# Routing bookkeeping between the images and the expert blocks: dump rows written one image earlier, block limits loaded ahead, three counting products

## The chip, the cores and the metric

The kernel runs on one core of a Trainium2 chip. The metric is the device time of one execution in microseconds. The engines are PE (TensorE), DVE (VectorE), ACT (ScalarE), POOL (GpSimd) and SP (SyncE, which here only issues DMAs and waits).

## The reference, cut to what matters

16 images, each 256 tokens of 256 features after a token-mixing layer, get a class token in front, pass a gated recurrence over the sequence, and then a mixture of experts with one shared and eight routed experts, two of which each token uses:

```python
h = h + attn(layernorm(h))            # recurrence over 257 tokens
xf = layernorm(h)
shared = gelu(xf @ Wfc_s + bfc_s) @ Wproj_s + bproj_s
topk_p, topk_i = top_k(softmax(xf @ Wr), 2)     # then normalised
for e in range(8):
    routed += (gelu(xf @ Wfc[e] + bfc[e]) @ Wproj[e] + bproj[e]) * gate[:, e:e+1]
h = h + shared + routed
```

Each of the 4097 different rows (16 x 256 tokens, and the class row, which is the same for all images) goes to exactly two experts, so the kernel computes the routed part only for the rows that an expert gets.

## The kernel before, in words

**Images.** The kernel goes through steps t = 0 to 18. In step t PE, ACT, DVE and POOL work on up to four images at once: image t is projected, image t - 1 is mixed and goes through the gates, image t - 2 is normalised for the experts, and image t - 3 goes through the router and the shared expert. Steps 4 to 15 are a loop of pairs; steps 0 to 3 and 16 to 18 are written out by hand. The order of the work on each engine is a list of calls written by hand (`step` and the calls around it), and semaphores tie the engines together.

**Routing.** Each expert has a list in the DRAM tensor `v_rows`, and `run` holds, for each, the row behind its last one. For image n, DVE takes the two best experts of each token (`best`, `second`) and writes the mask `rmask` (128 tokens x 2 tiles x 8 experts, L1935). PE counts: `ranks` (L868 to L876) gives for each token how many tokens before it chose the same expert (`ps_rank`) and the image's total per expert (`ps_tot`), with three products of 8 columns at L871 and two at L874. DVE adds `run` (L1950, L1951), picks the slots (`slots_out`, L1963 to L1972), and POOL scatters the rows of `v` into the lists with four indirect DMAs (`rows_out`, L517). The class row is routed behind image 13's step (`cls_route`, `cls_logits`) and uses the same mask and `ps_tot`.

**Dump rows.** The lists are read in blocks of 256 rows. Rows behind a list's end must carry an output row that does no harm, so the second block of each list is filled with `tail_rows` in step 2 (`seconds`, L393), and behind the end of each list 256 more are written once all images are counted: DVE casts `run` into `ends_i` behind image 15 (L1954), and SP, in `experts_sync`, loads each end (L429) and writes 256 dump rows from there (L430), eight times, then waits for all eight, for the class row's scatters and for the images' scatters, and loads the first block of list 0 into R (`load_rows(0, 0)`, L424). Behind that it stores image 15 (L356).

**Blocks.** DVE works out from `run` how many blocks each expert gets and writes `bounds` (L2198 to L2210), the limits of the blocks. Each expert has a loop over its blocks on each engine. For a block, PE transposes R (L1226), ACT makes the high part xh (L1559), DVE the low part xl (L2231), and PE runs the first layer (L739) and the second (L755), each in three products of high and low parts. PE and ACT load all eight limits into registers ahead of the first expert (`experts`, L1258 to L1261); on PE this stands behind the transposes of block 0, on ACT behind `high_x(0)`. POOL adds the results to `out` with indirect DMAs (L700).

**SP's queue in the last steps** is: store of image 12 (step 16), of image 13 (step 17), of image 14 (step 18), each waiting for DVE's sum (L1984), and then `experts_sync`.

**POOL's** also holds `next_low_second` (L503, two subtractions that make the low part of the second layer's weights) between the steps, and `rows_out(18, 0)`, image 15's scatters, as its last item of the images.

Of the kernel before, what the change touches and what calls it, by code (L numbers as in the profile page):

```python
# [22 lines left out]
def vit_tower(nc, x, cls_tok, w_proj, bias_t, mask_t, out_w, ln_g, ln_b, w_in, w_r, w_i,  # L23
# [3 lines left out]
    ALU, ACT, AX = mybir.AluOpType, mybir.ActivationFunctionType, mybir.AxisListType  # L27
# [37 lines left out]
    with ctx:  # L65
        memory = ctx

        def sb(name, shape, dt=F32):
            return memory.enter_context(nc.sbuf_tensor(name, shape, dt))
# [49 lines left out]
        ridx = sb("ridx", [P, 2, LT])  # L119
        rone = [sb(f"rone{i}", [P, LT, NE]) for i in range(2)]  # L120
        rmax = [sb(f"rmax{i}", [P, LT]) for i in range(2)]
        rmask = sb("rmask", [P, LT, NE], F32R)
        ones_r = sb("ones_r", [P, P], F32R)
        before_r = sb("before_r", [P, P], F32R)
        rdif = sb("rdif", [P, LT])
# [101 lines left out]
        ps_ri = ps("ps_ri", [P, 2, L])  # L227
        ps_ip = ps("ps_ip", [P, FT, L])
        ps_lg = ps_h[:, 0, 0:2 * LT * NE].rearrange("p (t e) -> p t e", e=2 * NE)
        ps_rank = ps_h[:, 0, 64:64 + LT * NE].rearrange("p (t e) -> p t e", e=NE)  # L230
        ps_tot = ps_h[:, 0, 128:128 + NE]

        fc_loop = [ps_proj[:, 0, :], ps_proj[:, 2, :]]
        proj_flat = ps_proj[:].rearrange("p h n -> p (h n)")
# [123 lines left out]
        def mixer_sync(sp):  # L358
            def load_x(n, par):

                after(sp, proj_ready, LT * (n - 1))
                sp.dma_start(X[par][0:C, :], x[n]).then_inc(x_loaded[par], 16)

            rows = "(t p) m -> p t m"
            sp.dma_start(c_row[:], cls_tok).then_inc(cls_loaded, 16)
            sp.dma_start(wproj[:], w_proj).then_inc(proj_loaded, 16)
            load_x(0, 0)
            with nc.allow_non_contiguous_dma(reason="256 values as columns"):
                for i, src in enumerate((b_r, b_i, log_a, b_in)):
                    sp.dma_start(col_raw[:, i], src.rearrange("(t p) -> p t", p=P)  # L370
                                 ).then_inc(prep_loaded, 16)
            for dst, src in ((mask_sb, mask_t), (ewT, bias_t)):
                sp.dma_start(dst[:], src.rearrange(rows, p=P)).then_inc(prep_loaded, 16)
            for dst, src in zip(gates_raw, GATE_W):
                sp.dma_start(dst, src.rearrange(rows, p=P)).then_inc(gate_w_loaded, 16)
            load_x(1, 1)
            for dst, src in ((wout_sb, w_out), (outw_sb, out_w)):
                sp.dma_start(dst[:], src.rearrange(rows, p=P)).then_inc(w_loaded, 16)
            sp.dma_start(route_sb[:], w_route.rearrange(rows, p=P)).then_inc(w_loaded, 16)
            for dst, src in ((lng_bc, ln_g), (bout_bc, b_out)):  # L380
                sp.dma_start(dst[:], src.rearrange("(a m) -> a m", a=1).to_broadcast([P, M])
                             ).then_inc(w_loaded, 16)
            sp.dma_start(lnb_bc[:], ln_b.rearrange("(a m) -> a m", a=1).to_broadcast([P, M])
                         ).then_inc(lnb_loaded, 16)

            def x_in(t, par):
                if live(t):
                    load_x(t, par)

            def seconds(t, par):  # L390
                sp.wait_ge(lines, 2)
                for e in range(NE):
                    sp.dma_start(v_rows[e * LIST + BLK:e * LIST + 2 * BLK, :]  # L393
                                 .rearrange("(p a) m -> p a m", a=2), tail_rows[:]
                                 ).then_inc(seconds_stored, 16)

            def base_out(t, par):
                if live(t - 4):
                    store_base(sp, t - 4)

            def step(t, par):
                x_in(t, par)
                base_out(t, par)

            x_in(2, 0)
            seconds(2, 0)
            x_in(3, 1)
            base_out(3, 1)
            with sp.Fori(PEEL // 2, NIMG // 2) as pair:
                step(pair * 2, 0)  # L410
                step(pair * 2 + 1, 1)
            base_out(16, 0)
            base_out(17, 1)
            base_out(18, 0)

        def experts_sync(sp):
# [7 lines left out]
                sp.dma_start(R[:], rows(source)).then_inc(rows_loaded, 16)  # L424


            sp.wait_ge(ends_ready, 1)
            for e in range(NE):
                end = sp.value_load(ends_i[0:1, e:e + 1], min_val=e * LIST, max_val=e * LIST + TOK)  # L429
                sp.dma_start(v_rows[bass.ds(end, BLK), :].rearrange("(p a) m -> p a m", a=2),  # L430
                             tail_rows[:]).then_inc(tails_stored, 16)
            sp.wait_ge(tails_stored, 16 * NE)
            sp.wait_ge(cls_scattered, 32)
            for i in range(2):
                sp.wait_ge(scattered[i], 16 * 2 * LT * (NIMG // 2))
# [84 lines left out]
        def mixer_pool(pool):  # L520
# [77 lines left out]
            def rows_out(t, par):  # L598
                if live(t - 3):
                    n = t - 3  # L600
                    if isinstance(n, int) and n == 0:
                        pool.wait_ge(seconds_stored, 16 * NE)
                    pool_wait(pool, slots_ready, n + 1)
                    for k in range(2):
                        for lt in range(LT):
                            scatter(pool, V[1 - par][:, lt, :], slots[1 - par][:, k, lt:lt + 1],
                                    scattered[1 - par])
# [150 lines left out]
                    last.then_inc(y_ps, 1)  # L758

        LAG = 3  # L760

        def mixer_tensor(pe):
            def columns(row, dst, copies):
# [102 lines left out]
            def ranks(n):  # L866

                pe.wait_ge(mask_done, n + 1)  # L868
                for lt in range(LT):
                    for k in range(lt + 1):  # L870
                        pe.matmul(ps_rank[:, lt, :], (before_r if k == lt else ones_r)[:],  # L871
                                  rmask[:, k, :], start=(k == 0), stop=(k == lt))
                for k in range(LT):
                    last = pe.matmul(ps_tot, ones_r[:], rmask[:, k, :], start=(k == 0),  # L874
                                     stop=(k == LT - 1))
                last.then_inc(rank_ready, 1)  # L876

            def transpose_y(n):
                if isinstance(n, int) and n == 0:
# [340 lines left out]
        def experts_tensor(pe):  # L1220
# [26 lines left out]
            for j in range(HT):  # L1247
                for q, (g, w) in enumerate(((GH, W2H), (GH, W2L), (GL, W2H))):
                    last = pe.matmul(cls_y[0:2, :], g[:, j, BLK:WIDE], w[0][:, j, :],
                                     start=(j == 0 and q == 0), stop=(j == HT - 1 and q == 2))  # L1250
            last.then_inc(y_ps, 2)
            transpose_rows(0)
            pe.wait_ge(b_done, FT * NIMG)
            experts(pe, block)

        def experts(eng, block, start=None, finish=None):

            eng.wait_ge(bounds_ready, 1)  # L1258
            limits = [0] + [eng.value_load(bounds[0:1, g:g + 1], min_val=g * MIN_BLKS,
                                           max_val=MAX_BLK - (NE - g) * MIN_BLKS)  # L1260
                            for g in range(1, NE + 1)]  # L1261
            for g in range(1, NE + 1):
                if start:
                    start(g, g % 2, g // 2)
                with eng.Fori(limits[g - 1], limits[g]) as b:
                    block(b, g % 2, g)
                if finish:
                    finish(g, g % 2)
# [287 lines left out]
        def experts_scalar(act):  # L1556
            def high_x(b):
                act.wait_ge(pt_ready, b + 1)
                act.copy(XH[0][:, :, 0:BLK], ps_t[:]).then_inc(xh_ready, 1)  # L1559

            def start(g, i, nth):

                act.wait_ge(biases_loaded[i], nth * 32 + 32)

            def block(b, i, g):
                for j in range(HT):
                    gelu(act, b + NIMG, i, j, fc_after)
                    if j:
                        high_g(act, b + NIMG, j - 1)
                high_g(act, b + NIMG, HT - 1)  # L1570
                high_x(b + 1)

            high_x(0)
            experts(act, block, start)


        def low_g(dve, b, j, width=BLK):
# [4 lines left out]
        def mixer_vector(dve):  # L1582
# [52 lines left out]
            def constants():  # L1635
# [14 lines left out]
                dve.wait_ge(consts, CONSTS)  # L1650
                dve.tensor_copy(iota_m[:], iota_i[:])
                dve.tensor_copy(ones_r[:], ones_pp[:])
                dve.tensor_copy(before_r[:], before[:])
                dve.tensor_copy(list_f[:], list_i[:])
                dve.tensor_copy(run[:], list_i[:])
# [43 lines left out]
            def cls_c():  # L1699
# [17 lines left out]
                choose(chain, 0)  # L1717
                choose(chain, 1)
                chain(dve.tensor_tensor(rhit[:], rone[0][:], rone[1][:], ALU.add))
                chain(dve.tensor_scalar(rmask[:], rhit[:], valid, None, ALU.mult))  # L1720
                assert count[0] == CLS_MASK, count
                dve.tensor_tensor(rdif[:], rmax[1][:], rmax[0][:], ALU.subtract
                                  ).then_inc(dif_done, 1)
# [207 lines left out]
            def second(t, par):  # L1931
                if live(t - 3):
                    n = t - 3
                    choose(chain_of(n, 6), 1)
                    dve.tensor_tensor(rmask[:], rone[0][:], rone[1][:], ALU.add  # L1935
                                      ).then_inc(mask_done, 1)
                    dve.tensor_tensor(rdif[:], rmax[1][:], rmax[0][:], ALU.subtract
                                      ).then_inc(dif_done, 1)
# [1 line left out]
            def places(t, par):  # L1940
                if live(t - 3):
# [7 lines left out]
                    dve.wait_ge(rank_ready, n + 1)  # L1949
                    chain(dve.tensor_tensor(rpos[:], ps_rank, over_lt(run), ALU.add))  # L1950
                    dve.tensor_tensor(run[:], run[:], ps_tot, ALU.add).then_inc(run_ready, 1)  # L1951
                    if isinstance(n, int) and n == NIMG - 1:
                        dve.wait_ge(run_ready, NIMG + 1)
                        dve.tensor_copy(ends_i[:], run[:]).then_inc(ends_ready, 1)  # L1954

            def slots_out(t, par):
# [448 lines left out]
```

## Time and profile before

| | us |
|---|---|
| median of 3 runs | 1001.7 |
| the runs | 1001.1, 1005.56, 1001.7 |
| profiled execution | 1007.98 |
| its span | 1006.3 |
| PE busy | 946.8 (94%), 6825 instructions |
| DVE busy | 675.8 (67%), 2091 instructions |
| POOL busy | 380.8 (38%), 470 instructions |
| mean granted clock | 0.961 |

The span runs from the first to the last instruction of the profiled execution; 1.7 us lie around it. A granted clock of 1.00 is TensorE at 2.4 GHz, 0.50 is 1.2 GHz. All rows here are of this one execution.

### The profile page before, as it was taken

The page shows a single profiled execution, that of the slowest core. Times are in us where ns is not written, and L with a number is a line of the kernel's source. Part 1 is how long each engine was busy: PE and PEld are TensorE (multiplying, and loading weights), DVE is VectorE, ACT ScalarE, POOL GpSimd, SP SyncE. Part 2 cuts the span into 40 slices and gives each one's busy share as a digit, 9 for nine tenths or more (in the row PEclk, how much of TensorE's full clock was granted, in tenths as well). Part 3 has the DMA queues.
Part 4 walks back from the last instruction along what each step waited for, and adds up shares of the span by engine and source line. Part 5 has one row for each costly group of instructions (what it writes and reads, how often), then busy time and mean ns, then how long its engine had stood idle before and what let it go on. Part 6 is the DMA issues. An engine that isn't in the chain of part 4 may idle for free.

```text
span 1006.3 us, 21535 instructions
## 1 busy us (share of the span) xinstructions
PE 946.8 (94%) x6825; PEld 887.4 (88%) x6825; DVE 675.8 (67%) x2091; ACT 458.2 (46%) x1132; POOL 380.8 (38%) x470
## 2 busy tenths in 40 slices
PE   6979999999999999999886799999999999999996
PEld 4768899888898888898785799999999999999996
DVE  3588878887788877779777355654646456554643
ACT  2214344443444443444232355555555555555553
POOL 5282433333433424324524235342423435352322
PEclk9779999999999999999979799999999999999998
DMA  9315111001111001100013626473362825464222
GB/s 267 135 30 154 43 43 43 21 21 42 42 42 38 16 30 42 42 32 22 23 36 137 212 43 174 91 202 57 73 183 42 215 50 122 138 162 103 45 42 32
DMA packets 48163, 82.71 MB, mean 82 GB/s; under 512 B 6415, under 2 KB 30881, under 8 KB 48130
## 3 DMA queue, kind: packets, MB, share of 16 engines
q0 software_dynamic: 31056, 57.46, 23.7%
q1 hardware_dynamic: 17074, 24.83, 8.3%
q8 instruction: 17, 0.28, 0.1%
q14 instruction: 16, 0.13, 0.0%
HBM read 55.34 MB, written 26.96 MB: 82 GB/s over the span
## 4 chain that ended last, share of the span: by engine, by line
PE 60%; issue 19%; POOL 8%; DVE 7%; DMA 2%; ACT 1%; POOLq 1%; SPq 1%; DVEq 0%
PE ps_nd L755 17%; PE ps_proj L739 14%; PE ps_ri L739 6%; PE ps_nd L917 5%; PE ps_proj L822 5%; POOL out L700 5%; PE ps_ip L739 4%; PE ps_h L905 3%; PE ps_ip L890 2%; PE ps_t L829 2%; DMA R<-v_rows 1%; PE ps_t L1226 1%; DVE rden L1757 1%; DVE E L1750 1%; DVE yb L1984 1%
## 5 line engine op out<-in xcount | busy, mean ns | idle before, releaser
L1579 DVE TENSOR_TENSOR GL<-g_act,GH 128x256 fp32r<-128x256 f32 (+1 forms) x416 | 170.6, 423 | 169.8 <-ACT GH L1280 168.3
L1275 ACT ACTIVATE g_act<-ps_proj,fcb 128x256 f32<-128x256 f32 (+1 forms) x272 | 129.5, 476 | 284.9 <-PE ps_proj L739 264.0
L755 PE MATMUL ps_nd<-w2h,GH 128*128 128x256 f32 x832 | 240.9, 290 | 2.1 <-DVE GL L1579 2.1
L755 PE MATMUL ps_nd<-w2h,GL 128*128 128x256 f32 x832 | 233.9, 281 | 0.0
L755 PE MATMUL ps_nd<-w2l,GH 128*128 128x256 f32 x832 | 233.1, 280 | 0.0
L755 PEld LDWEIGHTS ps_nd<-w2h,GH 128*128 128x128 f32 x832 | 156.5, 188 | 6.3 <-issue 1.6
L1280 ACT CAST GH<-g_act 128x256 fp32r<-128x256 f32 (+1 forms) x416 | 161.0, 401 | 1.1
L755 PEld LDWEIGHTS ps_nd<-w2l,GH 128*128 128x128 f32 x832 | 157.1, 189 | 0.0
L755 PEld LDWEIGHTS ps_nd<-w2h,GL 128*128 128x128 f32 x832 | 156.5, 188 | 0.0
L739 PE MATMUL ps_proj<-xh,w1h 128*128 128x256 f32 (+1 forms) x544 | 127.8, 317 | 13.4 <-DVE E L1750 8.7
L700 POOL DMA_INDIRECT out<-yb,rows_to x72 | 115.5, 1605 | 16.7 <-issue 14.0
L739 PE MATMUL ps_proj<-xl,w1h 128*128 128x256 f32 (+1 forms) x544 | 112.5, 289 | 0.0
L739 PEld LDWEIGHTS ps_proj<-xh,w1h 128*128 128x128 f32 x544 | 87.7, 194 | 27.9 <-issue 17.9
L739 PE MATMUL ps_proj<-xh,w1l 128*128 128x256 f32 (+1 forms) x544 | 111.9, 288 | 0.0
L336 POOL TENSOR_TENSOR carrier_pool<-minus_half 1x1 f32<-1x1 f32 x48 | 11.1, 232 | 204.6 <-DVE slots L1972 112.1
L739 PEld LDWEIGHTS ps_proj<-xl,w1h 128*128 128x128 f32 x544 | 87.2, 196 | 0.0
L739 PEld LDWEIGHTS ps_proj<-xh,w1l 128*128 128x128 f32 x544 | 86.7, 195 | 0.0
L517 POOL DMA_INDIRECT v_rows<-v,slots x64 | 68.9, 1076 | 32.4 <-issue 16.6
L822 PE MATMUL ps_proj<-wproj,x 65*128 65x256 f32 x256 | 71.4, 426 | 6.7 <-DMA x<-x 6.1
L822 PEld LDWEIGHTS ps_proj<-wproj,x 65*128 65x128 f32 x256 | 64.4, 327 | 9.6 <-issue 7.2
L336 POOL TENSOR_TENSOR carrier_y<-minus_half 1x1 f32<-1x1 f32 x36 | 9.5, 264 | 166.9 <-DVE yb L2299 166.9
L917 PE MATMUL ps_nd<-E,ewT 128*128 128x512 f32 x128 | 69.7, 676 | 2.8 <-DVE E L1750 2.8
(263 smaller groups left out, 1844.1 us busy)
## 6 DMA issues: line engine op xcount, KB each, us to landing
R<-v_rows SPq DMA_DIRECT2D x37, 260.0 KB
w1h<-fc_w POOLq DMA_DIRECT2D x9, 1024.0 KB, 7.0
w2h<-pj_w POOLq DMA_DIRECT2D x9, 1024.0 KB, 9.8
stage<-fc_w POOLq DMA_DIRECT2D x9, 1024.0 KB, 11.7
stage<-pj_w POOLq DMA_DIRECT2D x9, 1024.0 KB, 14.0
v_rows<-tail_rows SPq DMA_DIRECT2D x16, 260.0 KB, 3.0
x<-x SPq DMA_DIRECT2D x16, 256.0 KB, 3.5
out<-yb SPq DMA_DIRECT2D x16, 256.0 KB, 2.2
```

What stands on the lines that cost most here:

```text
L336: return pool.tensor_tensor(carrier[use][:], half, half, ALU.add)
L517: pool.indirect_dma_start(out=v_rows, out_offset=bass.IndirectOffsetOnAxis(ap=where_to, axis=0), in_=source, in_offset=None).then_inc(sema ...
L700: pool.indirect_dma_start(out=out, out_offset=bass.IndirectOffsetOnAxis(ap=rows_to[:, a:a + 1], axis=0), in_=yb[:, a, :], in_offset=None, ...
L739: last = pe.matmul(dst, w[a][:, k, cols], rhs, start=(q == 0), stop=(q == len(parts) - 1))
L755: last = pe.matmul(banks[a], g[:, j, a * P:(a + 1) * P], w[i][:, j, :], start=(j == 0 and q == 0), stop=(j == HT - 1 and q == 2))
L822: last = pe.matmul(ps_proj[:, h, :], head_view(par, lt, h), wproj[:, h, :], start=True, stop=True)
L829: last = pe.transpose(ps_t[:, f, lt * P:(lt + 1) * P], src[:, lt, f * P:(f + 1) * P], ident[:])
L905: last = pe.matmul(ps_h[:, lt, :], YT[:, f, lt * P:(lt + 1) * P], outw_sb[:, f, :], start=(f == 0), stop=(f == FT - 1))
L917: last = pe.matmul(ps_nd[:, tt, :], ewT[:, s, tt * P:(tt + 1) * P], E[:, s, :], start=(s == 0), stop=(s == LT - 1))
L1275: act.activation(g_act[:, j % G_SLOTS, 0:width], banks[j % len(banks)][:, 0:width], ACT.Gelu_apprx_tanh, bias=fcb[i][:, j:j + 1]).then_inc ...
L1280: act.copy(GH[:, j, 0:width], g_act[:, j % G_SLOTS, 0:width]).then_inc(gh_done, 1)
L1579: dve.tensor_tensor(GL[:, j, 0:width], g_act[:, j % G_SLOTS, 0:width], GH[:, j, 0:width].bitcast(F32), ALU.subtract).then_inc(gl_done, 1)
```

## The change

1. The dump rows. `ends_i` is cast behind image 14 and not image 15. SP's eight loads and writes move out of `experts_sync` to step 18, between the store of image 13 and that of image 14, and each writes 512 rows (image 15 can add up to 256 to a list, over the first of them). `experts_sync` no longer waits for them; instead POOL waits for all eight ahead of image 15's scatters.
2. The limits. They are loaded by a function of its own, `block_limits`: on PE behind the class row's products and ahead of the transposes of block 0, on ACT ahead of `high_x(0)`. On PE eight products of 256 columns follow, into `ps_t`, whose result is not used.
3. Counting. `rmask` becomes part of a tile with a row of zeros ahead of it. One product of 24 columns with the all-ones matrix gives zeros, image half 0 and image half 1; one of 16 columns with the triangular matrix is added to the ranks; one of 8 adds half 0 to the total.

```diff
+        rmask_z = sb("rmask_z", [P, 1 + LT, NE], F32R)
+        rmask = rmask_z[:, 1:1 + LT, :]
...
+        ps_count = ps_h[:, 0, 64:64 + (LT + 1) * NE]
+        ps_rank = ps_count[:, 0:LT * NE].rearrange("p (t e) -> p t e", e=NE)
+        ps_tot = ps_count[:, LT * NE:(LT + 1) * NE]
...
+            def tails(t, par):
+                sp.wait_ge(ends_ready, 1)
+                for e in range(NE):
+                    end = sp.value_load(ends_i[0:1, e:e + 1], min_val=e * LIST,
+                                        max_val=e * LIST + TOK - BLK)
+                    sp.dma_start(v_rows[bass.ds(end, 2 * BLK), :]
+                                 .rearrange("(b p a) m -> p b a m", b=2, a=2),
+                                 tail_rows[:].unsqueeze(1).to_broadcast([P, 2, 2, W])
+                                 ).then_inc(tails_stored, 16)
...
             base_out(17, 1)
+            tails(18, 0)
             base_out(18, 0)
...
-            sp.wait_ge(ends_ready, 1)
-            for e in range(NE):
-                end = sp.value_load(ends_i[0:1, e:e + 1], min_val=e * LIST, max_val=e * LIST + TOK)
-                sp.dma_start(v_rows[bass.ds(end, BLK), :].rearrange("(p a) m -> p a m", a=2),
-                             tail_rows[:]).then_inc(tails_stored, 16)
-            sp.wait_ge(tails_stored, 16 * NE)
...
+                    if isinstance(n, int) and n == NIMG - 1:
+                        pool.wait_ge(tails_stored, 16 * NE)
                     pool_wait(pool, slots_ready, n + 1)
...
+        WARM = 8
...
                 pe.wait_ge(mask_done, n + 1)
-                for lt in range(LT):
-                    for k in range(lt + 1):
-                        pe.matmul(ps_rank[:, lt, :], (before_r if k == lt else ones_r)[:],
-                                  rmask[:, k, :], start=(k == 0), stop=(k == lt))
-                for k in range(LT):
-                    last = pe.matmul(ps_tot, ones_r[:], rmask[:, k, :], start=(k == 0),
-                                     stop=(k == LT - 1))
-                last.then_inc(rank_ready, 1)
+                pe.matmul(ps_count, ones_r[:], rmask_z[:].rearrange("p t e -> p (t e)"),
+                          start=True, stop=False)
+                pe.matmul(ps_count[:, 0:LT * NE], before_r[:],
+                          rmask.rearrange("p t e -> p (t e)"), start=False, stop=False)
+                pe.matmul(ps_tot, ones_r[:], rmask[:, 0, :], start=False, stop=True
+                          ).then_inc(rank_ready, 1)
...
             last.then_inc(y_ps, 2)
+            limits = block_limits(pe)
+            for _ in range(WARM):
+                pe.matmul(ps_t[:, 0, :], ones_r[:], W2H[0][:, 0, :], start=True, stop=True)
             transpose_rows(0)
             pe.wait_ge(b_done, FT * NIMG)
-            experts(pe, block)
+            experts(pe, limits, block)
...
+            limits = block_limits(act)
             high_x(0)
-            experts(act, block, start)
+            experts(act, limits, block, start)
...
+                dve.tensor_copy(rmask_z[:, 0, :], zeros[:, 0, 0:NE])
...
-                    if isinstance(n, int) and n == NIMG - 1:
-                        dve.wait_ge(run_ready, NIMG + 1)
+                    if isinstance(n, int) and n == NIMG - 2:
+                        dve.wait_ge(run_ready, NIMG)
                         dve.tensor_copy(ends_i[:], run[:]).then_inc(ends_ready, 1)
```

`block_limits` holds the eight loads that stood at the head of `experts`.

## Rows read from the trace of the kernel before

**Rows 1.** The page: PE's busy tenths in 40 slices of the span.

```profile
PE   6979999999999999999886799999999999999996
```

**Rows 2.** Chain of waits, 549 to 566 us: start, length, what.

```profile
549.11 2.58 DMA v_rows<-tail_rows
551.71 2.96 DMA R<-v_rows
...
554.71 1.13 PE ps_t L1226 x4
...
557.18 3.35 issue
560.53 2.93 PE ps_proj L739 x12
563.46 1.28 PE ps_ri L739 x6
```

**Rows 3.** Timeline of PE, 537 to 546 us: start, length, line, operation, operands.

```profile
537.15 0.27 PE L871 MATMUL ps_h<-rmask,before_r 128*128 128x8 f32 x1
...
537.73 0.49 PE L739 MATMUL ps_proj<-xh,w1h 128*128 128x258 f32 x2
...
541.13 0.28 PE L755 MATMUL ps_nd<-w2l,GH 128*128 128x256 f32 x1
...
545.40 0.28 PE L1249 MATMUL ps_h<-w2h,GL 128*2 128x256 f32 x1
```

**Rows 4.** Line 1259, the limits: duration ns min/median/max, first and last start.

```profile
L1259 PEldq TENSOR_LOAD <-bounds x8: 301/304/487, 554.8 to 559.6; - x8
L1259 PEldq SEQ_ASSERT  x8: 18/18/32, 555.6 to 560.1; - x8
L1259 ACTq TENSOR_LOAD <-bounds x8: 272/278/480, 555.9 to 559.8; - x8
```

**Rows 5.** Windows, two loop steps, the other ten alike in turn: length, busy us of each engine, granted clock, DMA.

```profile
229.20:260.80 31.60, 30.92 (x200) 27.91 (x199) 24.75 (x81) 13.84 (x32) 11.19 (x14) 0.95 0.11 33
260.80:290.76 29.96, 29.28 (x199) 26.83 (x198) 24.58 (x81) 13.84 (x32) 11.20 (x14) 1.00 0.11 35
```

**Rows 6.** Timeline of DVE: image 13's sum, the idle behind it, the limits.

```profile
516.97 0.69 DVE L1984 TENSOR_TENSOR yb<-yb,h 128x512 f32<-128x512 f32 x1
...
519.89 0.69 DVE L1798 TENSOR_TENSOR h<-h,ps_ip 128x512 f32<-128x512 f32 x1 [1.89 <-PE ps_ip L890]
...
545.60 0.17 DVE L2210 CAST bounds<-c_end 128x8 int32<-128x8 f32 x1
```

**Rows 7.** Dump-row writes on SP, and a window while they ran (last columns: DMA share, GB/s).

```profile
L430 SPq DMA_DIRECT2D v_rows<-tail_rows x8: 332/333/357, 540.3 to 549.1; - x8
...
545.00:550.00 5.00, 0.68 (x6) 0.27 (x4) 3.42 (x18) 0.00 (x0) 0.96 (x1) 0.92 0.73 270
```

**Rows 8.** Image 15's scatters on POOL, and times from issue to landing.

```profile
540.73 1.22 POOL L517 DMA_INDIRECT v_rows<-v,slots  x1 [4.97 <-DVE slots L1972]
...
545.26 0.96 POOL L517 DMA_INDIRECT v_rows<-v,slots  x1 [0.30 <-issue]
...
DMA to landing us min/median/max: 2.1/2.5/5.1
```

**Rows 9.** Windows of half a microsecond: the granted clock falls and rises.

```profile
549.00:549.50 0.50, 0.00 (x0) 0.00 (x0) 0.00 (x0) 0.00 (x0) 0.00 (x0) 0.69 1.01 391
...
566.00:566.50 0.50, 0.50 (x6) 0.50 (x5) 0.00 (x1) 0.45 (x2) 0.48 (x2) 0.74 1.05 346
```

**Rows 10.** Timelines of DVE and POOL at 476 and 528 us.

```profile
476.16 5.38 DVE L1984 TENSOR_TENSOR yb<-yb,h 128x512 f32<-128x512 f32 x1
...
476.32 4.66 POOL L503 TENSOR_TENSOR w1l<-stage,w1h 128x1024 fp32r<-128x1024 f32 x2
...
528.56 5.08 DVE L1984 TENSOR_TENSOR yb<-yb,h 128x512 f32<-128x512 f32 x1
...
528.35 4.72 POOL L503 TENSOR_TENSOR w2l<-stage,w2h 128x1024 fp32r<-128x1024 f32 x2
```

More of the change, by code:

```diff
@@ L121, in vit_tower @@
         rmax = [sb(f"rmax{i}", [P, LT]) for i in range(2)]
-        rmask = sb("rmask", [P, LT, NE], F32R)
+        rmask_z = sb("rmask_z", [P, 1 + LT, NE], F32R)
+        rmask = rmask_z[:, 1:1 + LT, :]
         ones_r = sb("ones_r", [P, P], F32R)
@@ L229, in vit_tower @@
         ps_lg = ps_h[:, 0, 0:2 * LT * NE].rearrange("p (t e) -> p t e", e=2 * NE)
-        ps_rank = ps_h[:, 0, 64:64 + LT * NE].rearrange("p (t e) -> p t e", e=NE)
-        ps_tot = ps_h[:, 0, 128:128 + NE]
+        ps_count = ps_h[:, 0, 64:64 + (LT + 1) * NE]
+        ps_rank = ps_count[:, 0:LT * NE].rearrange("p (t e) -> p t e", e=NE)
+        ps_tot = ps_count[:, LT * NE:(LT + 1) * NE]
         fc_loop = [ps_proj[:, 0, :], ps_proj[:, 2, :]]
@@ L1251, in experts_tensor, with block_limits, experts @@
             last.then_inc(y_ps, 2)
+            limits = block_limits(pe)
+            for _ in range(WARM):
+                pe.matmul(ps_t[:, 0, :], ones_r[:], W2H[0][:, 0, :], start=True, stop=True)
             transpose_rows(0)
             pe.wait_ge(b_done, FT * NIMG)
-            experts(pe, block)
-        def experts(eng, block, start=None, finish=None):
+            experts(pe, limits, block)
+        def block_limits(eng):
             eng.wait_ge(bounds_ready, 1)
-            limits = [0] + [eng.value_load(bounds[0:1, g:g + 1], min_val=g * MIN_BLKS,
-                                           max_val=MAX_BLK - (NE - g) * MIN_BLKS)
-                            for g in range(1, NE + 1)]
+            return [0] + [eng.value_load(bounds[0:1, g:g + 1], min_val=g * MIN_BLKS,
+                                         max_val=MAX_BLK - (NE - g) * MIN_BLKS)
+                          for g in range(1, NE + 1)]
+        def experts(eng, limits, block, start=None, finish=None):
             for g in range(1, NE + 1):
@@ L1719, in cls_c @@
                 chain(dve.tensor_tensor(rhit[:], rone[0][:], rone[1][:], ALU.add))
-                chain(dve.tensor_scalar(rmask[:], rhit[:], valid, None, ALU.mult))
+                chain(dve.tensor_scalar(rmask, rhit[:], valid, None, ALU.mult))
                 assert count[0] == CLS_MASK, count
@@ L1934, in second @@
                     choose(chain_of(n, 6), 1)
-                    dve.tensor_tensor(rmask[:], rone[0][:], rone[1][:], ALU.add
+                    dve.tensor_tensor(rmask, rone[0][:], rone[1][:], ALU.add
                                       ).then_inc(mask_done, 1)
```

## The prediction

> **What bounds the kernel now.** I read the page's slices first [rows 1]: PE is busy for 94% of the span, in nearly every slice at 9 tenths. The exceptions are the start and the slices around 500 to 565 us, where the images end and the expert blocks begin. There I read the chain of waits [rows 2]. It runs from DVE's `ends_i` through SP, with eight loads of an end and eight writes of dump rows, from 540.3 [rows 7] to 549.11; the last lands after 2.58. Then R is loaded (2.96), PE transposes (1.13), ACT and DVE make xh and xl (1.34 together, 555.84 to 557.18), and 3.35 us follow in which PE's first product waits for nothing that the profile shows. The first product of block 0 starts at 560.53. PE's last product before that starts at 545.40 [rows 3], so some 15 us hold only four transposes. The 3.35 us are the limits: PE's queue has eight loads with checks between 554.8 and 560.1 [rows 4], and the products stand behind them. In the loop over images, one step takes 29.96 or 31.5 to 31.6 us, PE is idle in it for 0.68, and the long steps are those with the granted clock at 0.95 [rows 5].
>
> **The writes of dump rows.** Eight loads and eight issues leave SP's queue behind image 15's counts, and the wait for the landing goes. They come at step 18 instead, behind the store of image 13, whose sum is at 516.97 + 0.69 [rows 6]. So SP starts at about 518.2. The old eight went out from 540.3 to 549.1, one each 1.26 us [rows 7], so the new ones end their issue near 528. Each carries two blocks, 520 KB, in all 4.26 MB; at the 391 GB/s of the half microsecond from 549.0, with the engines' share at 1.01 [rows 9], that is 10.9 us, so all land by about 531. The bound from above is the 270 GB/s of the whole 5 us stretch [rows 7]: 15.8 us, by 536. Both are ahead of image 15's first scatter at 540.73 [rows 8], so POOL's new wait costs nothing; the cover is 5 to 10 us. Behind it on POOL stand only that image's four scatters. Queued behind the writes on SP is the store of image 14, whose sum ends at 533.64 [rows 10]: free. Image 14's scatters share the engines with the writes, but no one waits for their landing before 547. DVE's copy of the ends moves from image 15 to image 14: 0.18 plus its wait, about 0.25 us, ahead of 1.89 us that DVE idles at 518 [rows 6], and 0.2 is taken from image 15.
>
> What is late next is the scatter. The last one goes out at 545.26; over the transfers of `v_rows`, issue to landing is 2.1, 2.5 and 5.1 (least, median, most) [rows 8]. I take 2.5, since the writes that shared the engines are gone. R is then issued near 547.8 and lands near 550.7 (550.3 to 553.3 by the ends), not at 554.67.
>
> **The limits and the eight products.** PE's eight loads took 5.35 us [rows 4]. They now stand behind the class row's products and wait for `bounds`, cast from 545.60 to 545.77 [rows 6]. They end at about 551.1, where the rows have just landed, so only a little of them is hidden behind the rows and the rest decides. The eight spare products run next. The clock has been at its lower level (0.50, 1.2 GHz) since about 549.2 in this run, after PE fell idle at 545.7 [rows 3, 9], and a product of 256 columns takes 0.213 there (six in 1.28 us at 563.46) [rows 2]: eight are 1.7 us, 551.1 to 552.8. They stand ahead of the transposes on PE, so this is paid in full: the rows wait 2 us for them. At the upper level they would be 0.9 (the 37 steps from 541.13 to 545.40 are 0.115 each) [rows 3]. Then transposes 1.13, xh and xl 1.34 as now, with ACT's limits (some 4.4 us, from 555.9 to 560.3 now and from 545.8 then) loaded in time [rows 4]. The first product comes at 552.8 + 2.47 = 555.3, plus 0.2 for loop and wait: 555.5 against 560.53, a gain of **5.0**. Ends: 6.9 if the spare products cost nothing, 4.4 if the scatter lands late (R at 553.3, transposed by 554.4, products at 556.1).
>
> **What the eight bring.** The clock stayed low until about 566.2, 5.7 us into block 0 [rows 9]. If the eight products and the transposes behind them bring the clock up before block 0, all 5.7 us run at twice the speed: 2.8. If they don't, 0. The nearest row is the transposes at 554.71 [rows 2]: 1.1 us of work, then a gap of 4.7, and the clock stayed low over both. Now there are 2.8 us of work and a gap of 1.5; that is still nearer to 0 than to the upper end, and I take **0.6**.
>
> **Three counting products, not five.** The group of five starts at 537.15 and the next product at 537.73: 0.116 each [rows 3]. The new ones have 24, 16 and 8 columns with the same 128 x 128 weights. Since 8 columns and 256 columns both come at 0.115 or 0.116, I price them alike: 0.23 us less an image, 3.7 over 16. The Trainium skill, "TensorE: Matmul & The Clock Gate", section Back-to-back issue gap, gives some 25 ns for an isolated product of 1 to 64 columns; by that two fewer would save 0.8 over 16 images. The same section says that the spacing of pairs of load and product is set by both, and that fits the row, which decides. The 12 steps in the loop are PE's (its one wait, 0.68, hangs on PE's own earlier products through ACT and DVE): 2.8. Of the four written-out images PE waits for DVE in two; I count 0.2. Together **3.0**, between 2.0 and 3.7. The zero row and the wider tile are one DVE copy of 0.17 in the start: nothing.
>
> **Sum.** 5.0 + 0.6 + 3.0 = 8.6 us. The profiled run took 1007.98 with a span of 1006.3, so it would become 999.4. The median of the runs, 1001.7, is 6.3 below the profiled run. Nothing here says that the removed work differs between them, so I take the same 8.6 off the median: **993.1**. By about 0.5% (5 us) a measurement of this kernel can tell a difference from none.
>
> **The rivals.**
> *The clock falls elsewhere.* Every second step of the loop has a stretch at 0.5 just behind the 0.68 idle, and costs 1.55 to 1.64 us [rows 5]. Steps that are 0.23 shorter shift against whatever decides it. If three more of the 12 steps get one: +4.8, 997.9, no change by the bound. If three fewer: 988.3. For: it is so regular that the two lengths of step seem held in place. Against: neither direction is favoured. 0.14 and 0.10.
> *DVE is not held up in the timed runs.* The sum at L1984 takes 0.69 us in most images but 5.38 and 5.08 at 476.16 and 528.56, while POOL subtracts weights (L503) [rows 10]. The second is on the chain. The median run may lack it: then image 15's slots and the old writes come up to 4 us earlier, PE's end only 1.4 us earlier, and the seam gains 5.0 - 2.6 = 2.4. Sum 6.0, **995.7**. 0.10. The Trainium skill, "SBUF — State Buffer", section Who interferes with whom, says that a DVE instruction with two SBUF inputs contends with a GpSimd one that reads SBUF, and that whichever issues first holds the port. By that the first of the two sums, 0.16 ahead of POOL, should have run in 0.69, and the row disagrees: it was held too.
> *Slower: POOL's new wait.* Its place is ahead of image 15's scatters, its price each microsecond that the doubled writes land after 540.7. It cancels the gain if they land at 549.3, 8.6 later; landing at 555 it would give 1007.4. That is 4.26 MB in 37 us, 115 GB/s, where 270 to 391 was seen. The small scatters beside them would have to hold them up. 0.04.
> *The moved writes bring nothing* because the scatters land as late as the writes did: R at 553.3 is that case, and lies in the forecast's range, since the loads and the eight products hide 2 us of it.
>
> **Chances and range.** Forecast 0.62, more clock falls 0.14, fewer 0.10, no hold 0.10, late writes 0.04. The forecast's own bounds are 2.0 to 3.7, 4.4 to 6.9 and 0 to 2.8, so 988.3 to 995.3. Its lower end takes in the fewer falls too; the range goes on to 999.5, most of the way to what more falls leave with every term low (1001.7 - 6.4 + 4.8 = 1000.1). Faster: 0.60 + 0.10 + 0.07 = 0.77; same 0.19; slower 0.04.
>
> **What would show each step.** In the profile after: eight writes near 518 to 528 on SP, all landed before the scatters of image 15, with POOL waiting there for DVE's slots and not for a DMA; R issued near 548; PE's loads from 545.8 to 551 and the eight products right behind, ahead of the transposes; the first product of block 0 some 10 us behind the last of image 15's and the class row's, not 15; loop steps of 29.73. Wrong if POOL waits for the writes, if the loop steps keep their 61.5 us a pair (then the clock took the counting gain), if R and not PE is last at the transposes, or if the clock rises as late into block 0 as now.

## The result, and the profile after

The kernel after takes 1000.95 us in the median of 20 runs (999.47 to 1003.05). The kernel before, run beside it, takes 1006.0 in the median of 20 (1000.84 to 1007.6); the three runs shown ahead of the prediction, with 1001.7 in the middle, had two from its short end. The ratio is 0.9961 (95% interval 0.9949 to 0.9973): some 4 us less. The medians are 5 us apart; both kernels have two groups of runs, and a median jumps between them more than a mean does. I had forecast 8.6 us less and 993.1 us. 2.7 to 5.1 us less is what the interval holds.

The profiled run after took 1000.1 with a span of 998.5. The page's slices, to be held against [rows 1], still have PE at 9 tenths everywhere but at the start, in the last slice and at the seam between images and blocks; the clock row has one weak slice at the seam:

```profile
PE   6879999999999999999886999999999999999996
...
PEclk9989999999999999999999899999999999999998
```

The chain of waits of the kernel after through the seam (start, length, what), which answers to [rows 2]:

```profile
543.18 0.18 DVE bounds L2225
543.37 6.08 issue
549.45 2.07 PE ps_t L1262 x8
551.52 0.87 PE ps_t L1234 x4
...
552.41 0.59 ACT xh L1572
...
553.03 0.70 DVE xl L2246
...
553.77 2.93 PE ps_proj L748 x12
```

No DMA is left in it. The limits are the chain: 6.08 us from `bounds` to the first spare product, then 2.07 of spare products, then the transposes. From PE's last product of the class row (542.98) to block 0's first (553.77) it is 10.79 us, against 15.13 before [rows 2, 3]: 4.3 less, where I had 5.0.

The queues of SP and POOL in the timeline of the kernel after (start, length over all, line), which answer to [rows 7, 8]:

```profile
517.52 0.38 SPq L358 DMA_DIRECT2D out<-yb  x1
518.92 11.74 SPq L404 DMA_DIRECT2D v_rows<-tail_rows  x8
531.49 0.38 SPq L358 DMA_DIRECT2D out<-yb  x1
545.63 0.35 SPq L437 DMA_DIRECT2D R<-v_rows  x1
...
538.84 0.96 POOL L524 DMA_INDIRECT v_rows<-v,slots  x1 [5.26 <-DVE slots L1987]
...
542.85 0.96 POOL L524 DMA_INDIRECT v_rows<-v,slots  x1 [0.30 <-issue]
```

SP issues the writes of dump rows from 518.92 on, in 11.74 us; the last lands 5.0 us behind its issue at most, by 535.3, ahead of image 15's first scatter at 538.84. SP stores image 14 at 531.49, 0.03 behind the sum that it waits for. POOL waits for DVE's slots and not for the writes. R is issued 2.78 us behind the start of the last scatter. DVE's copy of R's last columns, which waits for R, starts at 548.63, so the rows lie there for 2.7 us until the transposes at 551.32.

### The profile page after: what moved, and what is told of

The parts are those of the page before. It is cut to its first block, busy times and chain, and to the rows that moved or that the text cites. A ratio compares the mean times of both kernels' runs of the same rounds, so it can differ in the third digit from the quotient of the medians.

```text
span 998.5 us, 21487 instructions
## 1 busy us (share of the span) xinstructions
PE 941.2 (94%) x6801; PEld 879.6 (88%) x6801; DVE 676.5 (68%) x2092; ACT 458.8 (46%) x1132; POOL 380.1 (38%) x470
## 4 chain that ended last, share of the span: by engine, by line
PE 59%; issue 21%; POOL 9%; DVE 7%; ACT 1%; POOLq 1%; DMA 0%; DVEq 0%; SPq 0%; ACTq 0%
PE ps_nd L764 17%; PE ps_proj L748 13%; PE ps_ri L748 6%; PE ps_nd L925 6%; PE ps_proj L832 5%; POOL out L709 5%; PE ps_ip L748 4%; PE ps_h L913 2%; PE ps_t L839 2%; PE ps_ip L898 2%; PE ps_t L1234 1%; POOL v_rows L524 1%; DVE E L1765 1%; POOL rstd L520 1%; DVE yb L1999 1%
## 5 line engine op out<-in xcount | busy, mean ns | idle before, releaser
L748 PE MATMUL ps_proj<-xh,w1h 128*128 128x256 f32 (+1 forms) x544 | 126.8, 315 | 10.1 <-DVE E L1765 8.7
L925 PE MATMUL ps_nd<-E,ewT 128*128 128x512 f32 x128 | 72.8, 702 | 2.8 <-DVE E L1765 2.8
```

The source lines that it names most:

```text
L748: last = pe.matmul(dst, w[a][:, k, cols], rhs, start=(q == 0), stop=(q == len(parts) - 1))
L925: last = pe.matmul(ps_nd[:, tt, :], ewT[:, s, tt * P:(tt + 1) * P], E[:, s, :], start=(s == 0), stop=(s == LT - 1))
```

## Where the counting gain went

Windows of the kernel after: two steps of the loop, the whole loop of 12 steps, and from its end to block 0 (length, busy us of the engines, clock, DMA). They answer to [rows 5]:

```profile
231.55:261.41 29.86, 29.18 (x197) 26.63 (x196) 24.59 (x81) 13.90 (x32) 10.98 (x15) 1.00 0.11 36
261.41:292.93 31.52, 30.84 (x197) 27.48 (x196) 24.79 (x81) 13.90 (x32) 10.69 (x15) 0.95 0.11 34
106.54:476.90 370.36, 361.64 (x2342) 325.67 (x2341) 298.63 (x970) 166.80 (x384) 136.98 (x173) 0.97 0.10 34
476.90:553.77 76.87, 59.88 (x448) 56.16 (x447) 59.90 (x211) 24.15 (x62) 32.63 (x30) 0.94 0.29 101
```

and the last two of the kernel before:

```profile
105.48:475.20 369.72, 361.01 (x2367) 327.92 (x2366) 298.77 (x970) 166.06 (x384) 136.97 (x172) 0.97 0.10 35
475.20:560.53 85.33, 62.98 (x446) 59.13 (x445) 60.49 (x216) 24.31 (x62) 33.39 (x31) 0.85 0.19 66
```

The stretch behind the loop, parted at PE's last product of the class row, before and then after:

```profile
475.20:545.40 70.20, 61.59 (x442) 58.41 (x440) 55.63 (x193) 23.73 (x61) 32.38 (x30) 0.90 0.15 52
545.40:560.53 15.13, 1.39 (x7) 0.72 (x5) 4.86 (x24) 0.59 (x1) 1.01 (x2) 0.63 0.40 134
...
476.90:542.98 66.08, 56.68 (x436) 53.63 (x434) 55.89 (x193) 23.56 (x61) 31.81 (x30) 0.97 0.29 106
542.98:553.77 10.79, 3.20 (x15) 2.53 (x13) 4.02 (x19) 0.59 (x1) 0.83 (x1) 0.72 0.25 74
```

A step without a clock fall takes 29.86 us, not 29.73: 0.10 less than before, where two products fewer should give 0.23. And the 12 steps together take 0.64 us *longer*, since seven of them have a fall and not six. The gain of the profiled run lies behind the loop: 85.33 to 76.87. Only half of that is the seam (15.13 to 10.79). The other 4.1 us lie ahead of it, in the last image steps (70.20 to 66.08), where the granted clock was 0.90 before and 0.97 after. They are mostly the clock's: it was low there for 13.7 us before and for 3.4 after. And they don't repeat: second traces of both kernels, further down, have 70.19 and 68.24 there, and the kernel with the counting part alone has 68.17.

The 0.13 that is missing in each step is seen in PE's timeline of the kernel after:

```profile
279.99 0.18 PE L879 MATMUL ps_h<-rmask_z,ones_r 128*128 128x24 f32 x1
280.02 0.26 PE L881 MATMUL ps_h<-rmask_z,before_r 128*128 128x16 f32 x1
280.13 0.25 PE L883 MATMUL ps_h<-rmask_z,ones_r 128*128 128x8 f32 x1
280.25 0.48 PE L748 MATMUL ps_proj<-xh,w1h 128*128 128x256 f32 x2
...
280.80 0.40 PE L748 MATMUL ps_proj<-xl,w1h 128*128 128x256 f32 x2
281.07 0.51 PE L748 MATMUL ps_ri<-UTH,gates_h 128*128 128x256 f32 x2
281.41 0.40 PE L748 MATMUL ps_ri<-UTH,gates_l 128*128 128x256 f32 x2
```

and DVE's:

```profile
280.32 0.69 DVE L1806 TENSOR_TENSOR UTL<-ps_t,UTH 128x512 fp32r<-128x512 f32 x1 [1.55 <-ACT UTH L1340]
```

The same two places in the kernel before, DVE and then PE:

```profile
278.07 0.68 DVE L1791 TENSOR_TENSOR UTL<-ps_t,UTH 128x512 fp32r<-128x512 f32 x1
...
278.97 0.40 PE L739 MATMUL ps_ri<-UTH,gates_h 128*128 128x256 f32 x2
```

U is the input of the gates, and UTL is the low part of its transpose: ACT and DVE make it from what PE transposes, and PE's gate products wait for it. The three counting products do what I priced: the group takes 0.26 (279.99 to 280.25), five took 0.48 in the loop. But behind them come only six products of the shared expert and then the gates, which wait for UTL, and DVE ends that at 281.01. Pairs of these products come 0.24 apart, and here 0.27 and 0.34 pass around the first gate product: 0.13 late. The counting products stood between the transposes of U and the gates, and were part of what covered ACT's and DVE's work on U. In the kernel before the first gate product starts 0.22 us behind the end of UTL in the steps without a fall, in every trace with three counting products 0.05 to 0.06 behind it. The busy time of PE doesn't show it: the wait is inside modelled ends, and no idle is reported.

## The experiments

Each kernel ran beside the kernel before, whose median was 1006.7 beside the first, third, fourth and fifth kernel below and 1006.5 beside the others; the ratios are to those runs.

**The counting part alone** (`rmask_z`, three products, the zero row; nothing else).

> The counting part alone. Theory A (cover): the five products stood between the transposes of U and the gates, so they covered the wait for UTL; a loop step without a clock fall goes from 29.96 to 29.87 us, not to 29.73, the first gate product comes about 0.13 us late, and 12 steps give 1.1 us. Rival (as predicted): 29.73, 2.8 us over the loop. Theory B (phase): whichever it is, the whole time moves by more than that, by where the clock falls: each fall more or less in the loop is 1.6 us.

Measured: 1006.16 us, ratio 0.9995 (0.9982 to 1.0008): nothing that these runs can tell, and 1.8 us less at the most. Windows of this kernel, the whole loop and a pair of steps:

```profile
105.94:476.49 370.55, 361.82 (x2342) 325.95 (x2341) 298.94 (x970) 166.67 (x384) 135.92 (x172) 0.97 0.10 34
260.80:292.31 31.51, 30.83 (x197) 27.57 (x196) 24.78 (x81) 13.90 (x32) 10.66 (x15) 0.95 0.09 33
292.31:322.21 29.90, 29.22 (x198) 26.66 (x196) 24.70 (x81) 13.87 (x32) 10.91 (x14) 1.00 0.11 35
```

The short step is 29.90, as in the cover theory: less than half of the saving reaches the step. The loop is 0.83 us longer than before with a seventh fall, which takes that back. The second theory said that the whole time would move by more than the steps show, and it did not: behind the loop this trace has 68.17 us to the class row's last product where the kernel before has 70.19 and 70.20, so there the clock gave 2 us back.

**Seven counting products instead of five**, on the kernel before:

```diff
+                for k in range(LT):
+                    pe.matmul(ps_h[:, 0, 192:192 + NE], ones_r[:], rmask[:, k, :], start=True,
+                              stop=True)
                 for k in range(LT):
                     last = pe.matmul(ps_tot, ones_r[:], rmask[:, k, :], start=(k == 0),
```

> The kernel before with seven counting products in place of five (the two more write columns that no one reads). Theory A (cover): five were just enough to cover UTL, so two more come in full: a step without a fall takes 30.19 us, not 29.96. Theory B (the falls take and give): all runs so far have falls in the loop 61.44 us apart, whatever a pair of steps takes, so the pair stays at 61.5 to 61.9 and the loop of 12 steps gets longer by less than 2.8 us, and the whole time by under 2. Rival (plain sum): 2.8 us in the loop, 3.7 in all.

Measured: 1004.87 us, ratio 0.9988 (0.9974 to 1.0002). Windows of the loop and of three steps in a row:

```profile
106.50:477.38 370.88, 362.16 (x2391) 329.58 (x2390) 298.72 (x971) 166.09 (x384) 137.10 (x173) 0.98 0.10 34
170.74:200.93 30.19, 29.51 (x202) 27.05 (x201) 24.58 (x81) 13.84 (x32) 11.18 (x15) 1.00 0.12 40
200.93:231.12 30.19, 29.51 (x201) 27.06 (x200) 24.68 (x82) 13.84 (x32) 10.68 (x15) 1.00 0.09 31
231.12:262.87 31.75, 31.07 (x201) 28.06 (x200) 24.68 (x81) 13.84 (x32) 11.17 (x15) 0.95 0.12 37
```

Two products more cost 0.23 in full (30.19 against 29.96), two fewer give 0.06 to 0.10. The gates start 0.45 us behind UTL here, 0.22 with five and 0.05 with three. So five were just enough cover, and both directions are shown. The loop gets 1.2 us longer, not 2.8, because only five steps have a fall now: every third and not every second through its middle. I had expected pairs held near 61.5; that was wrong in form (two short steps follow each other now), and right in what it does to the time: 32 products more a run, and no slower. The traced run, at 1009.15, is the longest of the twelve; why the median is below that of the kernel before is not shown.

**The limits alone** (`block_limits` ahead of the transposes on PE and ahead of `high_x(0)` on ACT, no spare products).

> The limits loaded ahead, without spare products. Step theory: the rows land as before, some 9.3 us behind PE's last product of the images, the eight loads are done by then, and from that last product to block 0's first it is 11.8 us instead of 15.1: 3.3 us less. Rival: the loads take PE's time elsewhere or the first product still waits, 14 us or more. Whole time, if the clock falls as before: 3 us less.

Measured: 1002.48 us, ratio 0.9945 (0.9926 to 0.9965). In its trace block 0 starts 11.34 us behind PE's last product: the rows landed at 8.8, and behind xl no wait is left, where 3.35 us stood [rows 2]. The seam gives 3.8 us.

**The dump rows alone** (SP's writes at step 18 with 512 rows each, POOL's wait, the cast at image 14).

> The dump rows alone. Step theory: R is issued 2.6 to 3 us behind PE's last product (before 6.3), the transposes start at 5.5, the eight loads then run behind them as before, and block 0 starts 11.3 us behind that product instead of 15.1: 3.8 us less. Rival: the scatters land as late as the old writes, 14 us. Whole time, if the clock falls as before: 3 to 4 us less.

Measured: 1003.36 us, ratio 0.9965 (0.9951 to 0.9978). Its chain of waits:

```profile
548.13 2.82 DMA R<-v_rows
...
551.00 1.13 PE ps_t L1233 x4
...
552.77 0.70 DVE xl L2238
553.47 3.32 issue
556.79 2.92 PE ps_proj L746 x12
```

R is issued 2.4 us behind PE's last product (545.75) and the limits stand behind xl as before: 11.04 us from product to product, 4.1 less.

**Both and the counting, without the eight spare products:**

```diff
-        WARM = 8
...
             limits = block_limits(pe)
-            for _ in range(WARM):
-                pe.matmul(ps_t[:, 0, :], ones_r[:], W2H[0][:, 0, :], start=True, stop=True)
             transpose_rows(0)
```

> The change without its eight spare products. Theory 1 (they cost more than they bring): the transposes start right behind the limits, at 6.4 instead of 8.3 us behind PE's last product, and block 0 at 8.9 instead of 10.8; the clock then stays low for up to 5.7 us of block 0 instead of 3.9, which takes 0.9 back: 1 us less than the change. Theory 2 (they pay): the clock stays low over 6 us or more longer, and the time is the same or longer.

Measured: 999.08 us, ratio 0.9921 (0.9907 to 0.9934), against 0.9961 (0.9949 to 0.9973) with them. The intervals are clear of each other, so the spare products cost time. How much is less sure: 4.0 us by the ratios, 1.9 by the medians (1000.95 and 999.08), since of the runs of the kernel before beside the change five in 20 lay below 1002, and of those beside this one 1 in 15. Block 0 starts 8.96 us behind PE's last product, and the clock is low for the first 2.8 us of it; with the spare products it is 10.79 and 4.1 in the trace above, which makes 2.5 us (1.8 and half of 1.3), and 10.66 and 0 in the second trace below, which makes 0.3. Theory 1 holds, and 1 us was too little.

**The same with five counting products** (dump rows and limits only).

> Dump rows and limits as in the change, five counting products as before, no spare products; beside the run of the change without its spare products (999.1 us) it tells what the three counting products bring. Theory (nothing): 998 to 1001 us, from PE's last product to block 0's first 9.0 us. Rival (they bring the 1.1 us that the short steps show, or the 3 us that I predicted): 1000.2 or 1002.

Measured: 1000.12 us, ratio 0.9928 (0.9905 to 0.995), seam 8.92 us. Beside 0.9921 that is no difference that these runs can tell; 3 us for the counting is excluded by the run above with the counting alone, 1 us is not excluded here.

**Five limits ahead of the transposes and three behind them**, no spare products:

```diff
-            limits = block_limits(pe)
-            for _ in range(WARM):
-                pe.matmul(ps_t[:, 0, :], ones_r[:], W2H[0][:, 0, :], start=True, stop=True)
+            pe.wait_ge(bounds_ready, 1)
+            limits = [0] + [limit(pe, g) for g in range(1, EARLY_LIMITS + 1)]
             transpose_rows(0)
+            limits += [limit(pe, g) for g in range(EARLY_LIMITS + 1, NE + 1)]
```

> The change with five limits loaded ahead of the transposes and three behind them, no spare products. Theory: the transposes start when the rows land (5.6 us behind the last product, not 6.4), the last three loads lie beside xh and xl, and block 0 starts at 8.1 instead of 8.9: 0.8 us less than with all eight ahead, 998.3 us. Rival: three loads with their checks take more than the 2.4 us beside them, and block 0 starts at 8.9 or later.

Measured: 999.46 us, ratio 0.9933 (0.9914 to 0.9952). Block 0 starts 7.73 us behind the last product, 1.2 earlier than with all eight ahead, but the whole time doesn't follow: in this trace block 0 has 4.5 us at the lower clock, not 2.8, which takes 0.8 back.

**Spare products between the limits** (42 in all, with GH and into `ps_ri`, where the change's eight went into `ps_t`):

```diff
-            limits = block_limits(pe)
-            for _ in range(WARM):
-                pe.matmul(ps_t[:, 0, :], ones_r[:], W2H[0][:, 0, :], start=True, stop=True)
+            def spare(count):
+                for _ in range(count):
+                    pe.matmul(ps_ri[:, 1, :], ones_r[:], GH[:, 0, 0:BLK], start=True, stop=True)
...
+            spare(8)
+            pe.wait_ge(bounds_ready, 1)
+            limits = [0]
+            for g in range(1, EARLY_LIMITS + 1):
+                limits.append(limit(pe, g))
+                spare(5)
             transpose_rows(0)
+            for g in range(EARLY_LIMITS + 1, NE + 1):
+                limits.append(limit(pe, g))
+                spare(3)
```

> The change with the spare products spread: eight behind the class row's, five behind each of the first five limits, then the transposes, then three limits with three products each. Theory (spare products help where they fill the idle time and stand ahead of nothing): the granted clock stays at 1.00 or falls for under 4 us, the transposes start when the rows land, 5.6 us behind the last product, block 0 starts at 8.0 to 8.5 and runs at full speed: 2 us less than the change without its spare products, 997 us. Rival (the loads wait behind the products, or the clock falls all the same): block 0 at 9.5 or later, 999 to 1001.

Measured: 996.72 us (four runs, 996.12 to 997.5), ratio 0.9904 (0.9881 to 0.9926): the lowest median of all, and each of its runs is below the fastest of the two kernels with three counting products and no spare ones (997.79 and 998.73). Its interval still overlaps theirs, and two of the six runs with five counting products and no spare ones were at 996.3 and 996.9. Its windows through the seam, to be read with [rows 9]:

```profile
545.00:550.00 5.00, 4.82 (x35) 4.18 (x34) 3.14 (x16) 0.00 (x0) 0.88 (x1) 1.00 0.45 125
550.00:553.00 3.00, 2.85 (x18) 2.02 (x18) 1.41 (x5) 0.59 (x1) 0.00 (x0) 1.00 0.16 56
553.00:560.00 7.00, 7.00 (x59) 6.89 (x59) 2.35 (x9) 4.20 (x11) 3.61 (x7) 1.00 0.39 95
```

The clock never falls at the seam, and its chain of waits shows the transposes starting when the rows land:

```profile
547.45 2.92 DMA R<-v_rows
550.37 0.04 issue
550.41 0.66 PE ps_t L1234 x4
551.07 0.60 PE ps_ri L1262 x3
```

Block 0 starts at 552.83, 7.8 us behind the class row's last product (545.05), and at full speed from the first product. xl is done at 552.42, and the chain ends in spare products (L1262) for its last pieces ahead of block 0, so the last group of three may still cost some tenths.

**Second traces of both kernels.**

> The kernel before, unchanged, for a second trace: its runs fall into a group near 1001 us and a larger one at 1004 to 1008. Theory (falls): the local steps are the same to 0.1 us, and a shorter run has less time at the lower clock, about 2 us of it for each 1 us. Rival: the shorter runs lack one of the two waits of DVE's sum at POOL's subtraction (5.1 and 5.4 us).

> As g1: the kernel before once more, for the other group of its runs.

> The changed kernel, unchanged, for a second trace: its runs lie at 1000.3 and 1002.3 us. Theory (falls): the seam is 10.8 us again to 0.1 us, and the 2 us are the clock's. Rival: the spare products bring the clock up early in one group and not in the other, so that block 0's low stretch differs by 4 us.

Measured: 1004.77 and 1004.64 for the kernel before, 999.66 for the change. Neither trace fell into the short group of the kernel before, so that group stays unexplained. Those two have spans of 1003.2 and 1003.0 against 1006.3, with 64.8 us at the lower clock in both against 71.7, not counting the last stretch, which runs to the end of the span: some 3.2 us of span for 6.8 us of clock, as half speed has it. Both of DVE's sums were held in each of the 13 traces, for 5.0 to 5.4 us, with 4.8 for the first one in three of them; so the rival that the hold is missing finds no support. In the second trace of the change the seam is 10.66 us, and the clock came up at 553.3, ahead of block 0 (windows: length, busy us, clock):

```profile
550.00:553.00 3.00, 2.66 (x12) 2.52 (x12) 0.00 (x0) 0.00 (x0) 0.00 (x0) 0.50 0.00 0
553.00:555.00 2.00, 0.60 (x4) 0.34 (x3) 1.07 (x3) 0.59 (x1) 0.00 (x0) 0.93 0.00 0
555.00:560.00 5.00, 5.00 (x42) 4.79 (x41) 1.79 (x7) 3.16 (x9) 1.34 (x4) 1.00 0.20 55
```

In the first trace the same products left 4.1 us of block 0 at the lower clock. I had expected this seam's low stretch to be the same in both, and it was not; the rival on record, a difference of 4 us, is what came, though the two runs are only 0.4 us apart. The three kernels that have both the dump rows and the limits but no spare products left 2.8, 5.0 and 4.5 us of block 0 low. So the eight may bring something in some runs; two traces against three don't show it.

## Why the prediction was wrong

**The counting term was mis-sized, and this is the step that failed.** I put 3.0 us and a lower bound of 2.0, on the ground that the loop's steps are PE's and that its one wait hangs on PE's own work. The trace of before showed no wait at the gates, and I took that as "no cover is lost" instead of asking how long UTL had been there when the gates came. Measured: 0.06 to 0.10 us a step without a fall, 0.7 to 1.2 over the loop if every step had that, a loop that got longer, and in whole time nothing (0.9995, 0.9982 to 1.0008). The price of a product was right.

**The clock falls took back what reached the loop.** I had them as a rival, "three more", with no direction favoured. There was one more in the loop in every trace with three counting products. But of the kernels with five, the one with the dump rows alone and the one with dump rows and limits had seven falls as well, so that three products cause the seventh is not shown. What goes with it in all traces is where the first fall lies: in the four with six falls it starts 10.1 to 10.3 us behind the start of the loop and the next one 61.44 later, in the others 10.4 to 11.3 us behind it, and the next one comes 30.72 later, in the very next step. From there falls are 61.44 apart in every trace with three or five products, but for the loop's end in both traces of the change, where the last fall comes 30.72 behind the one before it, and for the change without its spare products, where the third does. Why the first fall lies where it does is open. With seven products the distance is 92.16 and there are five. So in the loop a small saving in each step was given back, and a small cost was partly forgiven; over the whole run the last image steps made up for the extra fall (68.17 us against 70.20 with the counting alone), and nothing that the runs can tell is left of either. My sign "if the loop steps keep their 61.5 us a pair (then the clock took the counting gain)" came: pairs of 61.37 to 61.45 after where short and long steps take turns, 61.45 to 61.59 before.

**The seam was right in kind and 0.7 short.** Forecast 5.0, measured 4.3 in the first traces and 4.0 between the second ones (14.64 to 10.66). The loads took 6.0 us and not 5.35, as `issue` of 6.08 in the chain shows, and the spare products 1.9 to 2.1 and not 1.7. The rows landed 5.7 us behind PE's last product, the limits decided, and the spare products delayed the transposes in full: all as written. What the eight bring was put at 0.6; in the two traces block 0's low stretch was 4.1 and 0 us, where the kernel before had 5.7 and 2.8, so 0.8 and 1.4 us, of which the runs don't show how much is the eight products'. It was the cost that mattered: I had both terms (1.7 against 0.6) and added them up without saying that this part of the change is a loss. The runs say 0.9961 or 4 us with them, 0.9921 or 8 us without (1006.0 x 0.0079 = 7.9), and 1.9 us between the medians.

**The moved writes** cost nothing, as forecast, with less to spare. Eight issues of 512 rows took 11.74 us, 1.6 apart, where those of 256 rows were 1.26 apart, so they ended at 530.7 and not at 528, and the store of image 14 followed at 531.49 without a delay. POOL waited for DVE. The slower rival has no support.

**The base.** 8.6 was taken off the median of three runs, 1001.7, while 20 runs have 1006.0. Off that base the same forecast is 997.4; against 1000.95 the terms above, 3.0 for 0 and 5.0 for 4.3, make up the rest. The base alone is 4.3 us, more than the counting term, and the three runs that I took it from spread over 4.5 us. Of the 8.5 us by which the profiled run is shorter up to block 0 behind the loop, 4.1 came in the last image steps, mostly by the clock, and stood in no term of mine; that its whole time came down by 7.9 us, close to my 8.6, is luck.

DVE's sum and POOL's subtraction, once more: in the first trace of the kernel after, DVE's sum was held for 5.26 us from 526.20, when POOL's subtraction had started at 526.19. In the kernel before, the sum that started 0.16 ahead was held for 5.38 [rows 10], and so it was in ten of the 13 traces (0.15 to 0.17 ahead, 5.38 to 5.41 us). The Trainium skill, "SBUF — State Buffer", section Who interferes with whom, has the one that issues first hold the port: the first row agrees with it, the second doesn't.

## What to carry to other kernels

Before pricing a product that is taken off the bounding engine, look at what stands behind it and how long its input has been ready: where work is both load and cover, only the slack beyond the cover is gained, and a test with more of it (here seven instead of five) shows where the cover ends. Spare work that is to keep a clock up must fill idle time and stand ahead of nothing; eight in one lump behind the loads cost 2 to 4 us of a gain of 8, and 42 spread between the loads went with the lowest times. In a loop whose steps shift against the clock's falls, count the falls in a trace before believing a gain of tenths a step, take the base from more than three runs, and part a profiled gain by stage before giving it to the change.

## What the runs showed of the hardware that I had not expected

Products with 8, 16, 24 and 256 columns behind a load of 128 x 128 weights all came 0.11 to 0.12 us apart, but for the second counting product of each group, which the trace has 0.03 behind the first. A register load with its check on PE took 0.67 us on average in the kernel before (5.35 for eight) and 0.75 in the change (6.0 for eight). ACT loaded the same tile beside it in both; in the change two of the eight were longer, 0.86 and 1.09, where the others took 0.64 or so behind the first, and what held them is not shown. A falling clock locked onto a loop: with steps of 29.96 it fell 6 times in 12 (four traces) or 7 times (two traces), with 29.86 to 29.92 always 7 times (six traces), with 30.19 5 times, and the 12 steps took 369.7 us with 60 counting products (five in each), 370.4 and 370.6 with 36, and 370.9 with 84.
